# A relational graph layer: the gathers and the first coefficients of a node tile are begun under the last slots of the tile before, and the accumulators are zeroed by ScalarE

## The chip, the cores and the metric

The kernel runs on one core of one Trainium2 chip. The metric is the device time of one execution in microseconds (us); lower is better. TensorE is called PE, VectorE DVE, ScalarE ACT, GpSimd POOL and SyncE SP, as in the profile.

## What is computed

Two graph layers over 1250 nodes of 512 features and 21250 edges (sorted by destination). The first is four blocks of conditional layer norm, sparse attention and a two-layer perceptron. The second is the relational layer that this change is about:

```python
x = _layernorm(x + _L0_gnn_ref(...))                 # four attention blocks
# relational layer: 32 relations, 8 bases of 512 x 512
weight = jnp.einsum('rb,bio->rio', w_comp, bases)
h_rel  = jnp.einsum('ni,rio->rno', x, weight)
msg    = h_rel[etype, src] * norm
out    = jax.ops.segment_sum(msg, dst, num_segments=n_nodes) + h_bias
x = _layernorm(x + out)
```

Since the weight of a relation is a sum over 8 bases, the kernel does not form the messages. For each destination node n and each basis b it first sums `coef(edge, b) * x[src(edge)]` over the edges that end in n (into an accumulator), and then multiplies that sum by basis b.

## The kernel before

The relational stage is the last of the program, from about 2105 us on. The names of its parts:

- **Node tile.** The 1250 nodes are cut into NT = 10 tiles T of 125. The edges, sorted by destination, lie in chunks of 128; a tile reads SL = 20 consecutive chunks, called slots j = 0..19, from the chunk `first`, which is read out of a small table in memory (`entry`, L318 and L319, a register load). All four engines walk through the tiles and slots in the same order, and wait for each other by semaphores.
- **Gather** (POOL, `gather`, L554 to L566). An indirect DMA brings the 128 source rows of a slot into one of RG = 5 buffers `G`. The row numbers of five slots are converted at once (L558). A buffer is free when the slot five earlier has been multiplied (`rg_ps`, counted up by PE). The gathers of a tile are issued at L564.
- **Coefficients** (DVE, `offsets` L1343, `coefficients` L1348). For each block of four slots DVE makes a one-hot matrix of the destinations (L1354) and from it, times `coef`, the matrix `CO` of 128 columns a slot (L1358). `CO` has two buffers. `offsets` (L1345) is once a tile.
- **Slot** (PE, `slot`). Four fp32 matmuls of 128 x 128 x 128, `G` times `CO`, into PSUM bank j mod 4. It waits for its coefficients, its gather, and for the accumulate of the slot four earlier.
- **Accumulate** (DVE, L1372). The bank is added into the accumulator `YT[T % 3]` at a column that is loaded from a table. There are three accumulators of 128 x 4608 floats: YT[0] in `arena`, YT[1] and YT[2] in `hbuf`.
- **Product with the bases** (PE, `times_bases`). After each slot j = 4..19 of tile T, PE does two of the 32 matmuls (512 columns wide) of tile T - 1. So slots 0 to 3 have no such matmuls beside them. The 32 of the last tile stand alone at the end. When the last one of a tile is done, `rel_ps` is counted up.
- **Finish** (DVE and ACT, `finish`). Bias, layer norm and output of tile T - 2, after slot 7 of tile T. ACT does one square root in it (L735).
- **Extra slots.** Where a tile has more than 20 chunks, or a chunk spans more than 16 nodes, loops of extra slots follow behind slot 19 on POOL, PE and DVE, with trip counts from the table: three register loads (`x1`, `x2`, `xb`) and two branches on each engine. No tile of this input has any: the trace has no instruction of these loops.

At a tile's end POOL waits until slot 19 of the tile has been multiplied (`pool.wait_ge(s["rg_ps"], SL * T + SL)`), and goes on to the next tile only then. DVE makes offsets and the first coefficients of tile T + 1 behind the last accumulate of T and behind the extras. POOL zeroes the accumulators: YT[0] during the last attention block (L549), YT[1] and YT[2] between the gathers of tile 0 (L587), and from tile 2 to tile 8 that of tile T + 1 after five gathers of tile T (L590).

Of the kernel before, what the change touches and what calls it, by code (L numbers as in the profile page):

```python
# [11 lines left out]
ALU = mybir.AluOpType  # L12
ACT = mybir.ActivationFunctionType
AX = mybir.AxisListType

P = 128
ds = bass.ds
# [20 lines left out]
def graph_kernel(nc, A, out):  # L38
    N, D = A["x"].shape
    E = A["src"].shape[0]  # L40
    NB = A["L0_gnn_wq"].shape[0]
# [5 lines left out]
    NT = 10  # L47
# [28 lines left out]
    with ExitStack() as ctx:  # L76
# [110 lines left out]
        def bank(b, n=1):  # L187
            return ps[:, 512 * b:512 * (b + n)]
# [124 lines left out]

        FIRST, UNITS_BEFORE, UNITS, X1, X2, XBEFORE = range(TW)
        XMAX = NT * 8 * CH

        def entry(eng, w, c, hi=CW * CH):  # L318
            return eng.value_load(tabc[0:1, ds(TW * w + c, 1)], min_val=0, max_val=hi)  # L319
# [158 lines left out]
        def _(pool):  # L478
# [66 lines left out]
                pool.wait_ge(s["coef_done"], m + 1)  # L545

            pool.wait_ge(s["wo_ps"], NLN * (NB - 1) + LNQ["A", NT - 1] + 1)
            pool.memset(YT[0], 0.0).then_inc(s["yt_zero"], 1)  # L549
            pool.wait_ge(s["x1_out"], 16 * NT)  # L550
            pool.wait_ge(s["lnT_ready"], ln_base(NB))
            pool.wait_ge(s["tab_in"], 16)
# [14 lines left out]

            def extra_gathers(T, first, xbefore, trips, which):

                with pool.If(trips > 1), pool.Fori(1, trips) as k_:  # L570
                    c = nc.s_assert_within(first + ((k_ - 1) >> 3) + (SL if which else 0), 0, CHP - 1)
                    u = xbefore + k_
                    pool.wait_ge(s["rgx_ps"], u)
                    pool.tensor_copy(idxx[:, :], ed[:, 0, ds(c, 1)]).then_inc(s["rgx_idx"], 1)
                    pool.wait_ge(s["rgx_idx"], u)
                    pool.sem_inc(s["gate"], 1)
                    pool.indirect_dma_start(G[:, 0, :], None, x1_dram,
                                            bass.IndirectOffsetOnAxis(ap=idxx[:, 0:1], axis=0)
                                            ).then_inc(s["rgx_in"], 16)
                    pool.wait_ge(s["rgx_ps"], u + 1)  # L580

            for T in range(NT):
                first = entry(pool, T, FIRST, CH)
                for j in range(SL):
                    gather(T, j, first)
                    if T == 0 and j in (RG - 1, 2 * RG - 1):
                        pool.memset(YT[1 + j // RG], 0.0).then_inc(s["yt_zero"], 1)  # L587
                    if 2 <= T < NT - 1 and j == RG - 1:
                        pool.wait_ge(s["rel_ps"], T - 1)
                        pool.memset(YT[(T + 1) % 3], 0.0).then_inc(s["yt_zero"], 1)  # L590
                x1, x2, xb = entry(pool, T, X1, XMAX), entry(pool, T, X2, XMAX), entry(pool, T, XBEFORE, XMAX)
                pool.wait_ge(s["rg_ps"], SL * T + SL)
                extra_gathers(T, first, xb, x1, 0)
                extra_gathers(T, first, xb + x1 - 1, x2, 1)

# [17 lines left out]
        def _(act):  # L613
# [116 lines left out]
                            act.sem_inc(s["lnT_ready"], 1)  # L730

            for T in range(NT):
                act.wait_ge(s["rg_stats"], T + 1)
                act.activation(sd[:, 0:1], mv[:, 0, 1:2], ACT.Sqrt, bias=eps[0:TR]).then_inc(s["rg_std"], 1)  # L735

# [2 lines left out]
        def _(pe):  # L739
            def mm(o_, l_, r_, start=True, stop=True):  # L740
                return pe.matmul(o_, l_, r_, start=start, stop=stop)  # L741
# [256 lines left out]
            def extra_slots(xbefore, trips):  # L998

                with pe.If(trips > 1), pe.Fori(1, trips) as k_:  # L1000
                    u = xbefore + k_
                    pe.wait_ge(s["rgx_coef"], u)
                    pe.wait_ge(s["rgx_in"], 16 * u)
                    for k in range(KC):
                        last = mm(bank(6)[:, k * P:(k + 1) * P], G[:, 0, k * P:(k + 1) * P], COX[:, :])
                    last.then_inc(s["rgx_ps"], 1)
                    pe.wait_ge(s["rgx_acc"], u + 1)

            def times_bases(T, lo, hi):

# [10 lines left out]
                if hi == BS * KC:  # L1021
                    last.then_inc(s["rel_ps"], 1)

            pe.sem_inc(s["rgx_ps"], 1)
            share = -(-BS * KC // (SL - 4))
            for T in range(NT):
                for j in range(SL):
# [10 lines left out]
        def _(dve):  # L1038
# [65 lines left out]
            ch(dve.tensor_scalar(tA[0:W], cmB[0:W, 1, :], hi, lo, ALU.min, ALU.subtract))  # L1104
            ch(dve.tensor_tensor(tA[0:W], tA[0:W], tB[0:W], ALU.subtract))
            ch(dve.tensor_reduce(any_, tA[0:W], AX.X, ALU.max))
            ch(dve.tensor_scalar(any_, any_, WD - 0.5, 8.0, ALU.is_ge, ALU.mult))
            ch(dve.tensor_scalar(xone, n_, float(SL), any_, ALU.min, ALU.mult))
            ch(dve.tensor_scalar(xtwo, n_, float(SL), 0.0, ALU.subtract, ALU.max))
            ch(dve.tensor_scalar(xtwo, xtwo, 8.0, None, ALU.mult))  # L1110
            ch(dve.tensor_tensor(xsum_, xone, xtwo, ALU.add))
            dve.sem_inc(s["win_count"], 1)
            dve.wait_ge(s["win_prefix"], 1)
# [235 lines left out]
            def coefficients(T, b, first):  # L1349

                B = SL // 4 * T + b
                c = nc.s_assert_within(first + 4 * b, 0, CHP - 4)
                dve.wait_ge(s["rg_coef"], B) if B else None
                dve.tensor_tensor(OH, niota[:, :].unsqueeze(1).broadcast_to([P, 4, WD]),  # L1354
                                  nd[:, T % 2, ds(c, 4)].unsqueeze(2).broadcast_to([P, 4, WD]),
                                  ALU.is_equal).then_inc(s["rg_oh"], 1)
                dve.wait_ge(s["rg_oh"], B + 1)
                dve.tensor_tensor(CO[:, B % 2].rearrange("p j (b n) -> p j b n", b=BS),  # L1358
                                  OH.unsqueeze(2).broadcast_to([P, 4, BS, WD]),
                                  coef[:, ds(c, 4), :].unsqueeze(3).broadcast_to([P, 4, BS, WD]),  # L1360
                                  ALU.mult).then_inc(s["rg_coef"], 1)
# [12 lines left out]

            def extras(T, first, xbefore, trips, which):

                with dve.If(trips > 1), dve.Fori(1, trips) as k_:
                    c = nc.s_assert_within(first + ((k_ - 1) >> 3) + (SL if which else 0), 0, CHP - 1)
                    sub = (k_ - 1) & 7
                    u = xbefore + k_  # L1380
                    dve.wait_ge(s["rgx_ps"], u)
                    dve.wait_ge(s["rgx_acc"], u)
                    if which:
                        dve.tensor_scalar(unc, nd[:, T % 2, ds(c, 1)], -1.0e9, None, ALU.is_ge
                                          ).then_inc(s["rgx_unc"], 1)
                    else:
                        dve.tensor_scalar(unc, nd[:, T % 2, ds(c, 1)], 0.5 - WD, None, ALU.is_lt
                                          ).then_inc(s["rgx_unc"], 1)
                    dve.wait_ge(s["rgx_unc"], u)
                    dve.tensor_scalar(OHX, iota16[:, ds(T * TR + WD * sub, WD)], ed[:, 1, ds(c, 1)], unc,  # L1390
                                      ALU.is_equal, ALU.mult).then_inc(s["rgx_oh"], 1)
                    dve.wait_ge(s["rgx_oh"], u)
                    dve.tensor_tensor(COX.rearrange("p (b n) -> p b n", b=BS),
                                      OHX.unsqueeze(1).broadcast_to([P, BS, WD]),
                                      coef[:, ds(c, 1), :].rearrange("p o b -> p (o b)").unsqueeze(2
                                                                      ).broadcast_to([P, BS, WD]),
                                      ALU.mult).then_inc(s["rgx_coef"], 1)
                    dve.wait_ge(s["rgx_ps"], u + 1)
                    to = YT[T % 3][:, :, ds(WD * sub, WD)]
                    dve.tensor_tensor(to, to, bank(6).rearrange("p (r n) -> p r n", n=WD), ALU.add  # L1400
                                      ).then_inc(s["rgx_acc"], 1)
# [16 lines left out]
                dve.sem_inc(s["dve_rgt"], 1)  # L1418
                dve.wait_ge(s["out_ready"], T + 1)

            dve.sem_inc(s["rgx_acc"], 1)
            first = entry(dve, 0, FIRST, CH)
            offsets(0)
            coefficients(0, 0, first)
            for T in range(NT):
                for b in range(SL // 4):
                    if b < SL // 4 - 1:
                        coefficients(T, b + 1, first)
                    for j in range(4 * b, 4 * b + 4):
                        accumulate(T, j, first)  # L1430
                    if b == 1 and T >= 2:
                        finish(T - 2)
                x1, x2, xb = entry(dve, T, X1, XMAX), entry(dve, T, X2, XMAX), entry(dve, T, XBEFORE, XMAX)
                extras(T, first, xb, x1, 0)
                extras(T, first, xb + x1 - 1, x2, 1)
                if T < NT - 1:
                    first = entry(dve, T + 1, FIRST, CH)
                    offsets(T + 1)
                    coefficients(T + 1, 0, first)
            finish(NT - 2)  # L1440
            finish(NT - 1)

# [23 lines left out]
```

## Time and profile before

| | us |
|---|---|
| median of 3 runs | 2675.08 (2672.85 to 2681.23) |
| the profiled execution | 2676.25 |
| its span, first to last instruction | 2674.4 |
| relational stage: slot 0 of tile 0 starts | 2115.84 |
| slot 0 of tile 1 starts | 2154.18 |
| slot 0 of tile 9 starts | 2591.60 |
| its slot 19 and all products before the last tile's end | 2638.78 |
| the last tile's products end | about 2666.4 |

The span is what the instructions of the core cover. Starts are times from its first instruction. The engines' busy shares over the whole span are PE 88%, DVE 46%, ACT 26%, POOL 17%; they mix stages that have nothing in common, and ACT for instance is almost idle in the relational stage.

### The profile page before, as it was taken

To read this page: it belongs to the slowest core of one execution; us is meant where nothing else is said; L and a number is where in the kernel's file an instruction comes from. 1 tells how busy PE (TensorE), PEld (TensorE's weight loads), DVE (VectorE), ACT (ScalarE), POOL (GpSimd) and SP (SyncE) were. 2 spreads that over 40 slices of the span, in tenths; PEclk is the share of its full clock that TensorE was granted. 3 is DMA by queue.
4 is the path that set the end of the run, shared out by engine and by line. 5 is a ranking of instruction groups with operands and counts; after the bars stand their busy time and mean duration, and the time that the engine had idled before them with its cause. 6 is when DMAs were issued, how large, how long until landed. Compare 5 with 4: busy or idle time off the path is not lost. (4 is left out here: it accounts for less than half of the span.)

```text
span 2674.4 us, 37861 instructions
## 1 busy us (share of the span) xinstructions
PE 2365.0 (88%) x12852; PEld 1821.1 (68%) x12853; DVE 1232.4 (46%) x2585; ACT 697.9 (26%) x1015; POOL 466.9 (17%) x504
## 2 busy tenths in 40 slices
PE   1778599999989999998999998999999588899898
PEld 0677388886568888557888765888865455555564
DVE  7888644334543333555333455433345343443342
ACT  0111244442124444113444411444421000000000
POOL 5556550000000000000000000000000344443441
PEclk9988699999999999999999998999999799999999
DMA  1211010012000003000000300000051333433331
GB/s 23 85 28 29 3 15 12 12 45 67 20 25 12 4 12 99 19 22 21 12 12 0 108 16 25 13 12 12 30 176 42 116 106 102 114 105 87 98 116 43
DMA packets 84557, 126.72 MB, mean 47 GB/s; under 512 B 20233, under 2 KB 45867, under 8 KB 84249
## 3 DMA queue, kind: packets, MB, share of 16 engines
q1 hardware_dynamic: 63033, 71.78, 9.1%
q0 software_dynamic: 21376, 53.14, 7.5%
q8 instruction: 72, 1.18, 0.2%
q14 instruction: 76, 0.62, 0.1%
HBM read 109.10 MB, written 18.08 MB: 48 GB/s over the span
## 5 line engine op out<-in xcount | busy, mean ns | idle before, releaser
L741 PE MATMUL ps<-hbuf 128*125 128x125 bf16 (+2 forms) x5200 | 738.3, 299 | 129.7 <-DMA hbuf<-x_dram,idx 51.2
L741 PEld LDWEIGHTS ps<-hbuf 128*125 128x125 bf16 (+2 forms) x5200 | 653.8, 183 | 247.6 <-issue 101.3
L1264 DVE CUSTOM_DVE_ANT_0 hbuf<-ps,arena 125x1250 f32<-125x1250 f32 x160 | 233.4, 1459 | 335.2 <-PE ps L741 335.2
L658 ACT ACTIVATE hbuf<-hbuf,small 125x1250 f32<-125x1250 f32 x160 | 214.2, 1339 | 340.7 <-DVE small L1269 340.7
L549 POOL MEMSET arena<- 128x4608 f32 x1 | 3.9, 3940 | 1652.2 <-PE ps L741 1652.2
L741 PE MATMUL ps<-y_hi,w_hi 128*128 128x500 f32 (+1 forms) x576 | 213.5, 371 | 12.9 <-DVE y_lo L1193 10.7
L564 POOL DMA_INDIRECT hbuf<-x_dram,idx x200 | 191.3, 956 | 173.6 <-PE ps L741 117.5
L670 ACT ACTIVATE hbuf<-ps 125x1250 f32<-125x1250 f32 x160 | 194.6, 1216 | 45.3 <-PE ps L903 44.4
L741 PE MATMUL ps<-y_hi,w_lo 128*128 128x500 f32 (+1 forms) x576 | 205.6, 357 | 0.0
L741 PE MATMUL ps<-y_lo,w_hi 128*128 128x500 f32 (+1 forms) x576 | 205.6, 357 | 0.0
L903 PEld LDWEIGHTS ps<-ident,hbuf 125*125 125x125 f32 x1600 | 196.9, 188 | 6.7
L903 PE MATMUL ps<-ident,hbuf 125*125 125x125 f32 x1600 | 200.4, 272 | 0.0
L741 PE MATMUL ps<-arena,hbuf 128*125 128x512 f32 x384 | 182.9, 599 | 0.0
L538 POOL DMA_INDIRECT cfg<-in_L_gnn_w_comp,cfi x168 | 170.8, 1017 | 64.9 <-issue 47.6
L1372 DVE TENSOR_TENSOR hbuf<-hbuf,ps 128x512 f32 x120 | 82.6, 689 | 176.3 <-PE ps L741 166.8
L741 PE MATMUL ps<-hbuf,w 128*128 128x250 f32 x640 | 146.4, 388 | 11.9 <-ACT hbuf L609 11.9
L735 ACT ACTIVATE small<-small 125x1 f32<-125x1 f32 x10 | 3.0, 295 | 564.6 <-DVE small L1411 564.6
L741 PEld LDWEIGHTS ps<-hbuf,w 128*128 128x128 f32 x640 | 123.8, 196 | 34.9 <-ACT hbuf L609 20.1
L1239 DVE SCALAR_TENSOR_TENSOR qk_lo<-ps,bqk,qk_hi 128x500 fp32r<-128x500 f32 (+1 forms) x96 | 58.0, 646 | 194.1 <-ACT qk_hi L643 193.9
L741 PE MATMUL ps<-w,arena 128*125 128x512 f32 x320 | 145.3, 597 | 0.0
L741 PE MATMUL ps<-w,hbuf 128*125 128x512 f32 x320 | 143.9, 592 | 0.0
L741 PEld LDWEIGHTS ps<-y_hi,w_hi 128*128 128x128 f32 x576 | 110.7, 192 | 33.3 <-issue 12.2
(183 smaller groups left out, 2872.4 us busy)
## 6 DMA issues: line engine op xcount, KB each, us to landing
xs<-x_dram SPq DMA_DIRECT2D x4, 2500.0 KB
x_dram<-xs SPq DMA_DIRECT2D x40, 250.0 KB
w<-in_L_gnn_m_w SPq DMA_DIRECT2D x8, 1024.0 KB
arena<-in_L_gnn_bases SPq DMA_DIRECT2D x8, 1024.0 KB, 13.6
hbuf<-in_L_gnn_wq SPq DMA_DIRECT2D x16, 256.0 KB
hbuf<-in_L_gnn_wk SPq DMA_DIRECT2D x16, 256.0 KB
hbuf<-in_L_gnn_wv SPq DMA_DIRECT2D x16, 256.0 KB
w<-in_L_gnn_wo SPq DMA_DIRECT2D x4, 1024.0 KB
```

The source lines that it names most:

```text
L538: pool.indirect_dma_start(cfg[:, j, :], None, A["L1_gnn_w_comp"], bass.IndirectOffsetOnAxis(ap=cfi[:, j:j + 1], axis=0)).then_inc(s["cf_in ...
L549: pool.memset(YT[0], 0.0).then_inc(s["yt_zero"], 1)
L564: pool.indirect_dma_start(G[:, r, :], None, x1_dram, bass.IndirectOffsetOnAxis(ap=idx[:, q % 2, r:r + 1], axis=0)).then_inc(s["rg_in%d" % ...
L658: act.activation(S[0:TR, t % 2], S[0:TR, t % 2], ACT.Exp, bias=nmx[:, t:t + 1], scale=SCALE, accum_out=den[:, t:t + 1]).then_inc(s["exped" ...
L670: act.activation(PT[0:TR, q % 2, :, u * TR:(u + 1) * TR], ps_t3[0:TR, :, 0:TR], ACT.Copy).then_inc(s["pt_ready"], 1)
L735: act.activation(sd[:, 0:1], mv[:, 0, 1:2], ACT.Sqrt, bias=eps[0:TR]).then_inc(s["rg_std"], 1)
L741: return pe.matmul(o_, l_, r_, start=start, stop=stop)
L903: last = pe.transpose(ps_t3[0:TR, k, 0:TR], S[0:TR, t % 2, k * TR:(k + 1) * TR], ident[0:TR, 0:TR])
L1239: last = dve.scalar_tensor_tensor(qk_lo[:, m, c], src, bqk[:, m:m + 1], qk_hi[:, m, c].bitcast(F32), ALU.add, ALU.subtract)
L1264: dve.tensor_tensor_reduce(out=S[0:TR, t % 2], in0=ps_s[0:TR, 0:N], in1=Lb[:, t, :], scale=1.0, scalar=-3.0e38, op0=ALU.add, op1=ALU.max, ...
L1372: dve.tensor_tensor(to, to, bank(j % 4).rearrange("p (r n) -> p r n", n=WD), ALU.add).then_inc(s["rg_acc"], 1)
```

## The change

Four things change, all in the relational stage.

1. POOL's wait for slot 19 of the tile goes inside the branch that is taken only where there are extra slots. Without extras POOL runs on into the next tile's gathers, each of which still waits for its own buffer.
2. DVE's `offsets(T + 1)` stands before block 2 (slots 8 to 11) of tile T, and `coefficients(T + 1, 0)` at the head of block 4, ahead of the accumulates of slots 16 to 19. The loads and branches of the extras stay behind the last accumulate.
3. The accumulators are zeroed by ACT with a Copy out of a bf16 tile of zeros, 4608 elements wide: YT[0] when all products of the last attention block are done (`wo_ps`), YT[1] and YT[2] when `xs` is complete (`x1_ready`), and from then on that of tile T + 3 when the product of tile T is done. POOL has no memset left in the stage.
4. The extras' loops are nested (a trip is a chunk, with an inner loop of 8 for the pieces), with counts and start values of their semaphores to match. No tile here runs them.

```diff
@@ gpsimd
-            pool.wait_ge(s["wo_ps"], NLN * (NB - 1) + LNQ["A", NT - 1] + 1)
-            pool.memset(YT[0], 0.0).then_inc(s["yt_zero"], 1)
...
-                with pool.If(trips > 1), pool.Fori(1, trips) as k_:
...
+                with pool.If(trips > 1):
+                    pool.wait_ge(s["rg_ps"], SL * T + SL)
+                    with pool.Fori(1, trips) as k_:
...
                     gather(T, j, first)
-                    if T == 0 and j in (RG - 1, 2 * RG - 1):
-                        pool.memset(YT[1 + j // RG], 0.0).then_inc(s["yt_zero"], 1)
-                    if 2 <= T < NT - 1 and j == RG - 1:
-                        pool.wait_ge(s["rel_ps"], T - 1)
-                        pool.memset(YT[(T + 1) % 3], 0.0).then_inc(s["yt_zero"], 1)
                 x1, x2, xb = entry(pool, T, X1, XMAX), entry(pool, T, X2, XMAX), entry(pool, T, XBEFORE, XMAX)
-                pool.wait_ge(s["rg_ps"], SL * T + SL)
@@ scalar
+            def zero_yt(T):
+                act.activation(YT[T % 3].rearrange("p r n -> p (r n)").rearrange("p (a c) -> p a c", c=512),
+                               zeros[:, :].unsqueeze(1).broadcast_to([P, KC * BS * YW // 512, 512]), ACT.Copy
+                               ).then_inc(s["yt_zero"], 1)
+
+            act.wait_ge(s["wo_ps"], NLN * NB)
+            zero_yt(0)
+            act.wait_ge(s["x1_ready"], NT)
+            zero_yt(1)
+            zero_yt(2)
             for T in range(NT):
+                if T + 3 < NT:
+                    act.wait_ge(s["rel_ps"], T + 1)
+                    zero_yt(T + 3)
                 act.wait_ge(s["rg_stats"], T + 1)
@@ vector
                 for b in range(SL // 4):
+                    if b == 2 and T < NT - 1:
+                        following = entry(dve, T + 1, FIRST, CH)
+                        offsets(T + 1)
                     if b < SL // 4 - 1:
                         coefficients(T, b + 1, first)
+                    elif T < NT - 1:
+                        coefficients(T + 1, 0, following)
                     for j in range(4 * b, 4 * b + 4):
                         accumulate(T, j, first)
...
                 if T < NT - 1:
-                    first = entry(dve, T + 1, FIRST, CH)
-                    offsets(T + 1)
-                    coefficients(T + 1, 0, first)
+                    first = following
```

**POOL at the end of a tile.** The rows below are instructions in program order, with the semaphores that they wait for; `tabc` is the table of `entry`. First before, behind the last gather of a tile: the last of the three register loads, then the branch of the first extras.

```order
L319 TENSOR_LOAD tabc
L319 ISA x2
L570 COMPARE_AND_BRANCH [waits rg_ps]
L570 UNCONDITIONAL_BRANCH
L570 ISA
```

The same place in the changed kernel:

```order
L319 TENSOR_LOAD tabc
L319 ISA x2
L568 COMPARE_AND_BRANCH
L570 UNCONDITIONAL_BRANCH [waits rg_ps]
L570 ISA
```

The wait has moved from the branch itself, which every tile passes, to the first instruction inside it.

**Zeroing.** Before, POOL in tile 2: the load of `first`, the conversion of five row numbers, five gathers, the memset, and the next conversion.

```order
L319 TENSOR_LOAD tabc
L319 ISA x2
L558 ISA
L558 COPY idx<-ed 128x5
L564 DMA hbuf<-x_dram,idx 128x512 [waits rg_idx,rg_ps]
L564 DMA hbuf<-x_dram,idx 128x512 [waits rg_ps] x4
L590 MEMSET arena 128x4608 [waits rel_ps]
L558 ISA
L558 COPY idx<-ed 128x5
```

In the changed kernel ACT, behind the last attention block (YT[0], then YT[1] and YT[2], then that of tile 3 and the square root of tile 0):

```order
L728 ACTIVATE arena<-zeros 128x4608 [waits wo_ps]
L728 ACTIVATE hbuf<-zeros 128x4608 [waits x1_ready]
L728 ACTIVATE hbuf<-zeros 128x4608
L728 ACTIVATE arena<-zeros 128x4608 [waits rel_ps]
L742 ACTIVATE small<-small 125x1 [waits rg_stats]
```

No gather stands behind a memset any more; on ACT a square root stands behind each zeroing.

**DVE at the start of a tile.** Before, behind the last branch of the extras: the load of `first`, `offsets` (L1345), the coefficients of block 0 and those of block 1 (L1354 and L1358 each).

```order
L1377 COMPARE_AND_BRANCH
L1377 UNCONDITIONAL_BRANCH
L319 TENSOR_LOAD tabc
L319 ISA x2
L1345 SCALAR_TENSOR_TENSOR w<-clo,ed 128x188
L1354 ISA
L1354 TENSOR_TENSOR hbuf<-niota,w 128x64
L1358 ISA
L1358 TENSOR_TENSOR hbuf<-hbuf,coef 128x512
L1354 ISA
L1354 TENSOR_TENSOR hbuf<-niota,w 128x64
L1358 ISA
```

In the changed kernel, behind the same branch (L1361 and L1365 are the coefficients, L1372 and L1379 the accumulate's load and addition):

```order
L1384 COMPARE_AND_BRANCH
L1384 UNCONDITIONAL_BRANCH
L1361 ISA
L1361 TENSOR_TENSOR hbuf<-niota,w 128x64
L1365 ISA
L1365 TENSOR_TENSOR hbuf<-hbuf,coef 128x512
L1372 ISA
L1372 TENSOR_LOAD w
L1372 ISA x2
L1379 ISA
L1379 TENSOR_TENSOR hbuf<-hbuf,ps 128x32x16
```

Of the coefficients only those of block 1 are left here, and the first accumulate stands right behind them. PE's order of matmuls is the same in both kernels.

## Rows read from the trace of the kernel before

**Rows 1.** Windows of PE, tile 9 and sum of tiles 1-9: length, PE busy, PEclk.

```profile
2591.60:2638.78 47.18, 47.18 (x225) 0.96 0.38 111
sum 484.60, PE 433.72; mean PE 48.19
```

**Rows 2.** Waits of PE, 2202 to 2600 us: total, times, longest.

```profile
PE ps L741 <- DVE hbuf L1358: 26.7, 7, 3.9
PE ps L741 <- DMA hbuf<-x_dram,idx: 19.3, 8, 2.9
PE ps L741 <- issue: 5.0, 4, 4.1
```

**Rows 3.** Timeline, tile 3 to tile 4: start, length, what, idle before.

```profile
2309.44 1.05 PE L741 MATMUL ps<-hbuf 128*128 128x128 f32 x8
...
2312.57 0.96 POOL L564 DMA_INDIRECT hbuf<-x_dram,idx  x1 [0.83 <-POOL idx L558]
...
2313.92 0.35 DVE L1345 SCALAR_TENSOR_TENSOR w<-clo,ed 128x188 f32<-128x188 f32 x1 [2.59 <-issue]
...
2314.80 0.69 DVE L1358 TENSOR_TENSOR hbuf<-hbuf,coef 128x512 f32<-128x512 f32 x1
...
2316.03 5.39 PE L741 MATMUL ps<-hbuf 128*128 128x128 f32 x32 [3.82 <-DVE hbuf L1358]
...
2318.80 3.96 POOL L590 MEMSET hbuf<- 128x4608 f32 x1
...
2324.09 0.97 POOL L564 DMA_INDIRECT hbuf<-x_dram,idx  x1 [0.81 <-POOL idx L558]
...
2327.46 1.16 PE L741 MATMUL ps<-hbuf 128*128 128x128 f32 x8 [2.91 <-DMA hbuf<-x_dram,idx]
```

**Rows 4.** Timeline, gathers and memset of tile 0 on POOL.

```profile
2109.70 1.01 POOL L564 DMA_INDIRECT hbuf<-x_dram,idx  x1 [0.80 <-POOL idx L558]
...
2115.72 3.95 POOL L587 MEMSET hbuf<- 128x4608 f32 x1
...
2131.48 0.97 POOL L564 DMA_INDIRECT hbuf<-x_dram,idx  x1 [0.81 <-POOL idx L558]
...
2138.47 0.96 POOL L564 DMA_INDIRECT hbuf<-x_dram,idx  x1 [0.81 <-PE ps L741]
```

**Rows 5.** Timeline of PE, tile 0 and slot 0 of tile 1.

```profile
2115.84 7.12 PE L741 MATMUL ps<-hbuf 128*128 128x128 f32 x40 [18.66 <-DMA hbuf<-x_dram,idx]
...
2146.43 2.05 PE L741 MATMUL ps<-hbuf 128*128 128x128 f32 x16 [0.42 <-DMA hbuf<-x_dram,idx]
2154.18 2.05 PE L741 MATMUL ps<-hbuf 128*128 128x128 f32 x8 [5.70 <-DMA hbuf<-x_dram,idx]
```

**Rows 6.** Windows of 1 us of PE: length, busy (instructions), PEclk.

```profile
2066.00:2067.00 1.00, 0.24 (x1) 1.00 0.00 0
...
2317.00:2318.00 1.00, 1.00 (x7) 0.50 0.71 197
2320.00:2321.00 1.00, 1.00 (x9) 1.00 0.59 193
```

**Rows 7.** Timeline of PE, a wait in the last attention block.

```profile
2066.76 0.43 PE L741 MATMUL ps<-stack,condS 102*125 102x512 bf16 x1 [1.21 <-ACT hbuf L710]
```

**Rows 8.** Timeline of PE, edge counting: two register loads; the same with a loop's branch.

```profile
92.75 0.83 PE L741 MATMUL ps<-zeros 128*125 128x512 bf16 x3 [0.63 <-issue]
...
108.76 0.83 PE L741 MATMUL ps<-zeros 128*125 128x512 bf16 x3 [1.04 <-issue]
```

**Rows 9.** Timeline of PE, tile 9: its first product behind slots 0 to 4.

```profile
2597.94 1.88 PE L741 MATMUL ps<-arena,hbuf 128*125 128x512 f32 x4
2599.66 0.61 PE L741 MATMUL ps<-hbuf 128*128 128x128 f32 x4
```

**Rows 10.** Page, costliest groups: two activations of ACT.

```profile
L670 ACT ACTIVATE hbuf<-ps 125x1250 f32<-125x1250 f32 x160 | 194.6, 1216 | 45.3 <-PE ps L903 44.4
L735 ACT ACTIVATE small<-small 125x1 f32<-125x1 f32 x10 | 3.0, 295 | 564.6 <-DVE small L1411 564.6
```

More of the change, by code:

```diff
@@ L315, in graph_kernel @@
         FIRST, UNITS_BEFORE, UNITS, X1, X2, XBEFORE = range(TW)
-        XMAX = NT * 8 * CH
+        XMAX = NT * CH
         def entry(eng, w, c, hi=CW * CH):
@@ L568, in extra_gathers @@
             def extra_gathers(T, first, xbefore, trips, which):
-                with pool.If(trips > 1), pool.Fori(1, trips) as k_:
[L571 to L580, printed above, removed]
+                with pool.If(trips > 1):
+                    pool.wait_ge(s["rg_ps"], SL * T + SL)
+                    with pool.Fori(1, trips) as k_:
+                        c = nc.s_assert_within(first + (k_ - 1) + (SL if which else 0), 0, CHP - 1)
+                        u = xbefore + k_
+                        pool.wait_ge(s["rgx_ps"], 8 * u)
+                        pool.tensor_copy(idxx[:, :], ed[:, 0, ds(c, 1)]).then_inc(s["rgx_idx"], 1)
+                        pool.wait_ge(s["rgx_idx"], u)
+                        pool.sem_inc(s["gate"], 1)
+                        pool.indirect_dma_start(G[:, 0, :], None, x1_dram,
+                                                bass.IndirectOffsetOnAxis(ap=idxx[:, 0:1], axis=0)
+                                                ).then_inc(s["rgx_in"], 16)
+                        pool.wait_ge(s["rgx_ps"], 8 * u + 8)
             for T in range(NT):
@@ L1000, in extra_slots @@
                 with pe.If(trips > 1), pe.Fori(1, trips) as k_:
[L1001 to L1007, printed above, removed]
+                    with pe.Fori(0, 8) as sub:
+                        u = 8 * (xbefore + k_) + sub
+                        pe.wait_ge(s["rgx_in"], 16 * (xbefore + k_))
+                        pe.wait_ge(s["rgx_coef"], u)
+                        for k in range(KC):
+                            last = mm(bank(6)[:, k * P:(k + 1) * P], G[:, 0, k * P:(k + 1) * P], COX[:, :])
+                        last.then_inc(s["rgx_ps"], 1)
+                        pe.wait_ge(s["rgx_acc"], u + 1)
             def times_bases(T, lo, hi):
@@ L1022, in times_bases @@
                     last.then_inc(s["rel_ps"], 1)
-            pe.sem_inc(s["rgx_ps"], 1)
+            pe.sem_inc(s["rgx_ps"], 8)
             share = -(-BS * KC // (SL - 4))
@@ L1106, in _ @@
             ch(dve.tensor_reduce(any_, tA[0:W], AX.X, ALU.max))
-            ch(dve.tensor_scalar(any_, any_, WD - 0.5, 8.0, ALU.is_ge, ALU.mult))
+            ch(dve.tensor_scalar(any_, any_, WD - 0.5, None, ALU.is_ge))
             ch(dve.tensor_scalar(xone, n_, float(SL), any_, ALU.min, ALU.mult))
             ch(dve.tensor_scalar(xtwo, n_, float(SL), 0.0, ALU.subtract, ALU.max))
-            ch(dve.tensor_scalar(xtwo, xtwo, 8.0, None, ALU.mult))
             ch(dve.tensor_tensor(xsum_, xone, xtwo, ALU.add))
@@ L1375, in extras @@
             def extras(T, first, xbefore, trips, which):
[L1377 to L1380, printed above, removed]
+                with dve.If(trips > 1), dve.Fori(1, trips) as k_, dve.Fori(0, 8) as sub:
+                    c = nc.s_assert_within(first + (k_ - 1) + (SL if which else 0), 0, CHP - 1)
+                    u = 8 * (xbefore + k_) + sub
                     dve.wait_ge(s["rgx_ps"], u)
@@ L1419, in finish @@
                 dve.wait_ge(s["out_ready"], T + 1)
-            dve.sem_inc(s["rgx_acc"], 1)
+            dve.sem_inc(s["rgx_acc"], 8)
+            for name in ("rgx_unc", "rgx_oh", "rgx_coef"):
+                dve.sem_inc(s[name], 7)
             first = entry(dve, 0, FIRST, CH)
```

## Prediction

> **What bounds the kernel now.** I read the relational stage alone, since the change touches nothing before it. In the windows by tile, PE is busy for 433.72 of the 484.60 us from slot 0 of tile 1 to the last product beside tile 9's slots [rows 1], so PE sets the pace and the question is what its other 50.9 us wait for. The list of waits answers: 26.7 us at seven tile starts, 19.3 us for gathers, 5.0 us "issue", of which 4.1 is an eighth tile start [rows 2]. That makes 30.8 us at eight starts (tiles 2 to 9), 3.85 each.
>
> The timeline shows how one arises. Slot 19 of tile 3 ends at 2309.44 + 1.05 = 2310.49, and the products behind it at 2316.03 - 3.82 = 2312.21. POOL, which waited for slot 19, issues the first gather of tile 4 at 2312.57; slot 0 starts 3.46 us later. DVE had its first coefficients at 2314.80 + 0.69 = 2315.49 [rows 3]. So the view names DVE, but the gather's landing ended this wait; both must go for PE to start earlier. Then POOL's memset of 3.96 us stands between the fifth and the sixth gather: the sixth is issued at 2324.09 and slot 5 waits 2.91 us for it [rows 3].
>
> Tile 9 is the clean case: no memset in it, 47.18 us, PE busy throughout [rows 1]. Nine such tiles make 424.6, so 60.0 of the 484.60 us is above it: 30.8 of starts, 19.3 of landings, and 9.9 left. PE's busy time alone is 9.1 above (433.72 - 424.6). PE works slower there: PEclk is 0.50 behind the start's wait, 1.00 three microseconds later [rows 6].
>
> **The new tile boundary, step by step.** Let t be the end of slot 19.
>
> *POOL.* The gathers of slots 0 to 4 of the next tile are now issued as slots 15 to 19 free their buffers, the last at about t + 0.3. At 3.46 us to landing [rows 3] it is there at t + 3.8. POOL's loads and branches lie in its waits for PE.
>
> *PE.* Its products end at t + 1.72 (2312.21 - 2310.49). Then come three register loads and two branches, which no view shows alone here, because the old wait covered them. The nearest rows are in the counting stage: two loads make a gap of 0.63, and with a loop's branch 1.04 [rows 8]. So a load is about 0.31 and a taken branch 0.41; 3 x 0.31 + 2 x 0.41 = 1.75. From below, if PE's sequencer runs ahead over branches, 0.63 to 0.9; from above 3.82, the whole old gap [rows 3]. I take 1.75, because it is built from PE's own rows. Slot 0 starts at t + 3.47.
>
> *DVE.* Its last accumulate ends at 2313.92 - 2.59 = 2311.33, t + 0.84. The 2.59 us holds four loads and two branches [rows 3]; one load moves away, leaving 2.3. One block's coefficients take 2315.49 - 2314.27 = 1.22 [rows 3]. So the first accumulate starts near t + 4.6 and ends near t + 5.3. Slot 4 is the first to need it and the coefficients of block 1.
>
> *Slots 0 to 3.* At the full clock two bare slots took 2.05 us [rows 5], so four take 4.1. In tile 9 slot 5 starts at 2599.66, the pace from there to 2638.78 is 39.12 / 15 = 2.61 a slot, so slot 4 started at 2597.05, and slots 0 to 3 took 5.45 [rows 1, 9]. The difference, 1.35, is the slow clock. Does the clock fall in a gap of 1.75? A gap of 1.21 us left it at 1.00 [rows 6, 7]; gaps of 3.8 did not; the slot-5 gaps of 2.7 to 2.9 leave it up in some tiles and not in others (9.1 us of slower work in the sum above holds both). I take it that 1.75 leaves it up. A tile is then 47.18 - 1.35 = 45.8 long.
>
> *Covers.* Slot 4 starts at t + 3.47 + 4.1 = t + 7.6, so DVE is 2.3 early. The gather of slot 5 goes out when slot 0 ends, t + 4.5, and lands near t + 8.2; slot 5 comes at t + 10.2, 2.0 later. If a cover is overrun, each us of it costs one us in each of eight tiles.
>
> *Zeroing.* ACT takes 295 ns for 1 element and 1216 for 1250 [rows 10], 0.74 ns an element; 4608 make 3.7 us, or 4.5 by plain proportion. YT[0] can begin before gather 0, which waits for a copy of the same data to reach memory: done by 2109.70 + 4.5 = 2114.2, ahead of slot 0 at 2115.84 [rows 4, 5]. Later ones start at t + 1.7 and are needed a tile afterwards, some 49 us. Finish's square root is queued behind: DVE asks for it behind slot 7, after t + 15, and ACT is free at t + 6.2. Cost: nothing.
>
> *Moved DVE work.* Offsets and one coefficient block move to where DVE waits 1.9 us a slot; PE keeps its 2.61. Cost: nothing. The extras' new loops do not run.
>
> **Tile 0 and the start of tile 1.** Both memsets go. Gather 5 needs slot 0 multiplied, 2115.84 + 7.12/5 = 2117.3, and goes out near 2117.6; gather 9 waits for slot 4, 2122.96 [rows 5]. With the conversion, gather 10 is at 2125.1. Five gathers take 2138.47 - 2131.48 = 6.99 [rows 4], so slot 15 is at 2132.1, and tile 1's first would be at 2139.1; its loads and branches (four and two, 2.0 at PE's prices) stand in front here, as POOL has no wait to hide them: 2141.1, landing 2144.6. Before it was 2154.18 [rows 5]. Gain 9.6. POOL, not PE, sets this tile, and PE enters tile 1 after some 3 us without work, so I keep 47.2 for tile 1.
>
> **The sum.** Tile 1: 47.2. Tiles 2 to 9: 8 x (1.75 + 45.8) = 380.4. Together 427.6 against 484.60 [rows 1]: 57.0 less. That is 16.8 at starts (30.8 - 14.0), 19.3 of landings, 10.8 of slots 0 to 3, and 10.1 of PE's other slower work. With tile 0's 9.6 it is 66.6. The last products and the finish behind them stay. Span 2674.4 - 66.6 = 2607.8; the profiled execution has 1.85 outside its span (2676.25), which gives 2609.7; the median of the runs is 1.2 lower, so I predict **2608.5 us**.
>
> **The rivals.**
> - *The clock falls at each start all the same.* For it: gaps of 2.7 us did it in part. Against: 1.21 did not [rows 7]. Then slots 0 to 3 keep their 5.45: 8 x 1.35 = 10.8 back, 2619. Chance 0.18. Its example waits for DMA, as this kernel did; no row here has a gap of 1.75.
> - *PE's own loads and branches were under the old wait and take as long as it.* For it: DVE spends 2.59 us on four loads and two branches [rows 3]. Against: PE's price of 0.63 for two [rows 8]. At the upper end of 3.8 the starts stay as they were, clock and all: 8 x 2.05 + 10.8 = 27 back, 2636; at DVE's price (2.3) only 4 back. Chance of more than 2.8 us: 0.10. The Trainium skill, "Runtime: NRT & Kernel Launch", section "Instruction fetch mechanics", says that a taken branch may have to wait for instructions to be fetched; no trace here shows such a fetch apart, and its time would be this rival's.
> - *A new wait at slot 4 or 5*, DVE's coefficients or the gather, late by more than the 2 us of cover. An overrun of 2 us costs 16, 2625. Chance 0.05.
> - *Slower than before: the zeroing holds up the accumulates.* If a zeroing took Z instead of 3.7 us, the accumulate of slot 0 in tiles 3 to 9 would be late by Z - 49; to eat 66.6 us Z must pass 49 + 66.6/7 = 58.5 us, fifteen times what ACT's rows give. Chance 0.01.
> - *It does nothing measurable*: all that is freed goes into waits just as long. The order shows the wait gone from the path and rows name no other holder. Chance 0.01.
>
> My forecast keeps 0.65.
>
> **How the numbers follow.** Within the likeliest case PE's gap may be 0.63 (9.0 us less, 2599.5) or 2.3 (4.4 more, 2613), and tile 0 may give 3 less or more: its own range is 2597 to 2616. The range takes in the clock's rival and the wait's (2619, 2625) and stops short of 2636 plus its spread: 2597 to 2632. About 0.3%, 8 us, is what a measurement of this kernel can tell from no change; every case but the last two lies far beyond it: faster 0.97, same 0.01, slower 0.02.
>
> **What the profile after would show.** Right: PE's wait before slot 0 at 1 to 2.3 us, put down to "issue"; no wait at slot 5; tile starts 47.5 us apart; PEclk 1.00 across them; tile 1 at about 2144.6; ACT's zeroings of 3.7 to 4.5 us. Wrong would be: a gap near 3.8 with the gathers long landed (PE's branches); half clock behind a short gap; a wait for DVE at slot 4; a zeroing that reaches into the next tile but one.

## The result: 2589.61 us against 2677.34, ratio 0.967

| | before | changed |
|---|---|---|
| median of 4 runs, us | 2677.34 (2672.85 to 2681.23) | 2589.61 (2584.97 to 2594.19) |
| profiled execution: own time | 2676.25 | 2584.97 |
| its span | 2674.4 | 2582.8 |
| slot 0 of tile 0 starts | 2115.84 | 2108.27 |
| tile 0, slot 0 to slot 0 of tile 1 | 38.34 | 28.88 |
| tiles 1 to 9, to the start of the last products | 484.60 | 410.01 |
| the stage, sum of the last two | 522.94 | 438.89 |

The ratio is 0.9674, 95% interval 0.9657 to 0.9691; 87.7 us less at the medians. I predicted 2608.5 and a range of 2597 to 2632: the direction was right, the gain of 66.6 us too small, and the time lies below the range.

The spans differ by 91.6 us, of which 7.6 lie ahead of the stage, where the change does nothing. Slot 0 of tile 0 starts anywhere from 2108.27 to 2121.92 us in the profiles shown below, with no relation to what was edited. So I read the stage's length, from slot 0 of tile 0 to the start of the last tile's products. In three profiles of the changed kernel it is 438.89, 439.40 and 438.38 us. The change is worth 84.05 us there in the first pair of profiles.

The windows of PE by tile, as [rows 1] (length; PE busy; PEclk; DMA share; GB/s), now tiles 1, 2, 9 and the sum:

```profile
2137.15:2184.06 46.91, 45.63 (x224) 1.00 0.43 124
2184.06:2229.36 45.30, 45.30 (x226) 1.00 0.44 123
...
2501.67:2547.16 45.49, 45.49 (x226) 1.00 0.36 99
sum 410.01, PE 408.53; mean PE 45.39
```

PE is busy for 408.53 of 410.01 us at PEclk 1.00, where it was busy for 433.72 of 484.60 at 0.91 to 0.97. It does the same matmuls, so its own busy time fell by 25 us. Most of that is clock: length times (1 - PEclk), summed over the nine windows of before, is about 23 us. Part of the rest is only how rows are cut: where PE waits, a group's row reaches past the time at which the next one could have started. The waits of PE from tile 1's first product on, where [rows 2] held 51 us:

```profile
PE ps L748 <- DMA hbuf<-x_dram,idx: 0.2, 1, 0.2
```

The timeline at the start of tile 2 answers to [rows 3]. L728 is the zeroing, L1361 and L1365 the coefficients of block 1, L562 a gather, L1379 an accumulate:

```profile
2181.45 1.05 PE L748 MATMUL ps<-hbuf 128*128 128x128 f32 x8
2182.35 1.88 PE L748 MATMUL ps<-arena 128*125 128x512 f32 x4
...
2182.78 0.95 POOL L562 DMA_INDIRECT hbuf<-x_dram,idx  x1 [1.67 <-PE ps L748]
2183.74 0.20 POOL L556 CAST idx<-ed 128x5 int32 x1
2184.06 4.63 PE L748 MATMUL ps<-hbuf 128*128 128x128 f32 x40
2184.26 4.05 ACT L728 ACTIVATE arena<-zeros 128x4608 f32<-128x4608 bf16 x1 [77.36 <-PE ps L748]
2185.08 0.23 DVE L1361 TENSOR_TENSOR hbuf<-niota,w 128x64 f32<-128x64 f32 x1 [1.74 <-issue]
...
2185.90 1.10 POOL L562 DMA_INDIRECT hbuf<-x_dram,idx  x1 [1.97 <-PE ps L748]
2186.45 0.69 DVE L1379 TENSOR_TENSOR hbuf<-hbuf,ps 128x512 f32 x1 [0.28 <-issue]
...
2188.53 1.88 PE L748 MATMUL ps<-arena,hbuf 128*125 128x512 f32 x4
```

PE goes from the products of the old tile to slot 0 of the new one with no idle time at all, and slots 0 to 4 come at (2188.53 - 2184.06) / 5 = 0.894 us each. The gather of slot 4 leaves at 2182.78, that of slot 5 at 2185.90. The prediction's wait of 1.75 us is missing at tiles 2 to 9. One like it is there at one place only, the start of tile 1:

```profile
2137.15 2.02 PE L748 MATMUL ps<-hbuf 128*128 128x128 f32 x16 [1.68 <-DVE arena L1379]
```

### The profile page after: what moved, and what is told of

It reads as the page before. It is cut to its first block and busy times, and to the rows that moved or that the text cites. A ratio compares the mean times of both kernels' runs of the same rounds, so it can differ in the third digit from the quotient of the medians.

```text
span 2582.8 us, 37856 instructions
## 1 busy us (share of the span) xinstructions
PE 2331.5 (90%) x12852; PEld 1795.8 (70%) x12853; DVE 1229.2 (48%) x2584; ACT 738.4 (29%) x1025; POOL 427.9 (17%) x494
## 5 line engine op out<-in xcount | busy, mean ns | idle before, releaser
L748 PE MATMUL ps<-hbuf 128*125 128x125 bf16 (+2 forms) x5200 | 714.4, 293 | 73.6 <-DVE hbuf L1146 32.6
L748 PEld LDWEIGHTS ps<-hbuf 128*125 128x125 bf16 (+2 forms) x5200 | 632.8, 177 | 185.9 <-issue 82.6
L556 POOL CAST idx<-ed 128x5 int32 x40 | 8.1, 203 | 1714.6 <-DMA x_dram<-xs 1701.5
L562 POOL DMA_INDIRECT hbuf<-x_dram,idx x200 | 193.3, 967 | 218.1 <-PE ps L748 180.6
L1379 DVE TENSOR_TENSOR hbuf<-hbuf,ps 128x512 f32 x120 | 82.7, 689 | 125.4 <-PE ps L748 111.8
L748 PE MATMUL ps<-qk_lo,qk_hi 128*125 128x512 f32 (+1 forms) x480 | 130.4, 380 | 0.0
```

Of the source, the lines that this page charges most:

```text
L556: pool.tensor_copy(idx[:, q % 2, :], ed[:, 0, ds(first + j, RG)]).then_inc(s["rg_idx"], 1)
L562: pool.indirect_dma_start(G[:, r, :], None, x1_dram, bass.IndirectOffsetOnAxis(ap=idx[:, q % 2, r:r + 1], axis=0)).then_inc(s["rg_in%d" % ...
L1379: dve.tensor_tensor(to, to, bank(j % 4).rearrange("p (r n) -> p r n", n=WD), ALU.add).then_inc(s["rg_acc"], 1)
```

## The experiments

All edits are to the changed kernel unless the text says otherwise. "Back" is counted from its stage of 439 us.

**Scale.** The changed kernel again, in two of the three groups of runs.

> The changed kernel once more, as the scale for the others of this call: 2589.6 us plus or minus 5, relational stage (slot 0 of tile 0 to the last tile's slot 19) 438.9 us as in its first profile, with no wait of TensorE at the starts of tiles 2 to 9.

2590.62 us (2588.44 to 2592.97), ratio to before 0.9676 (0.9660 to 0.9692), stage 439.40.

> The changed kernel a third time, as the scale for the others of this call: 2590 us; stage from slot 0 of tile 0 to the last tile's products 439 us.

2592.71 us (2590.21 to 2599.34), ratio 0.9688 (0.9668 to 0.9708), stage 438.38.

**1. POOL's wait alone is put back.**

```diff
                 x1, x2, xb = entry(pool, T, X1, XMAX), ...
+                pool.wait_ge(s["rg_ps"], SL * T + SL)
                 extra_gathers(T, first, xb, x1, 0)
```

> POOL waits for slot 19 again at each tile's end; all else as changed. Theory (the landing of the next tile's first gather ended the old wait): gather 0 leaves 2.1 us after slot 19 as before and lands 3.4 us later, so TensorE waits about 3.8 us at each of nine starts, and slots 0 to 3 run 1.9 us longer at the lower clock: about 51 us back, 2641. Rival (the list of waits is right that DVE's coefficients ended it): nothing back, 2590.

2645.38 us (2639.09 to 2651.26), ratio 0.9874 (0.9853 to 0.9895); stage 493.59, 54 us back. The timeline at the start of tile 3:

```profile
2251.45 0.96 POOL L562 DMA_INDIRECT hbuf<-x_dram,idx  x1 [0.81 <-POOL idx L556]
2251.97 0.23 DVE L1362 TENSOR_TENSOR hbuf<-niota,w 128x64 f32<-128x64 f32 x1 [1.73 <-issue]
...
2254.89 5.38 PE L749 MATMUL ps<-hbuf 128*128 128x128 f32 x32 [3.77 <-issue]
```

The coefficients of block 0 have long been there; the rows show DVE at block 1's. Slot 0 starts 2254.89 - 2251.45 = 3.44 us after the gather is issued, and PE has waited 3.77, as in [rows 3]. So the landing of the first gather ended the old wait, although the list of waits named DVE. The rival, that nothing comes back, fell.

**2. DVE's offsets and first coefficients alone are put back.**

```diff
-                    if b == 2 and T < NT - 1:
-                        following = entry(dve, T + 1, FIRST, CH)
-                        offsets(T + 1)
...
-                    elif T < NT - 1:
-                        coefficients(T + 1, 0, following)
...
-                    first = following
+                    first = entry(dve, T + 1, FIRST, CH)
+                    offsets(T + 1)
+                    coefficients(T + 1, 0, first)
```

> Offsets and the first coefficients stand behind the last accumulate again; all else as changed. Theory: DVE has the coefficients 5.1 us after slot 19, so TensorE waits about 3.4 us at nine starts and loses 1.9 us each to the lower clock: about 48 us back, 2638; either wait alone holds nearly all of the start. Rival (the gather alone mattered): nothing back, 2590.

2628.52 us (2623.98 to 2629.78), ratio 0.9821 (0.9804 to 0.9837); stage 475.08, 36 us back. The starts of tiles 2 to 5:

```profile
2193.29 6.36 PE L748 MATMUL ps<-hbuf 128*128 128x128 f32 x40 [2.98 <-DVE hbuf L1365]
2243.46 4.73 PE L748 MATMUL ps<-hbuf 128*128 128x128 f32 x40 [2.99 <-DVE hbuf L1365]
2292.33 6.36 PE L748 MATMUL ps<-hbuf 128*128 128x128 f32 x40 [3.31 <-DVE hbuf L1365]
2342.81 4.73 PE L748 MATMUL ps<-hbuf 128*128 128x128 f32 x40 [3.29 <-DVE hbuf L1365]
```

Here the row's releaser is the true one. I expected 3.4 us each and 48 in all: the waits are 3.0 to 3.3 at tiles 2 to 9 (5.05 at tile 1), and the clock fell at only half of these eight starts, which the lengths show: five slots in 6.36 us or in 4.73. PEclk is 0.50 two microseconds into the first of these rows (2195 to 2197) and 1.00 at the same place of the second (2245 to 2247). Each of the two waits alone thus holds most of the old start; both had to go.

**3. The kernel before with only the zeroing moved to ACT** (POOL and DVE in the old order). This asks whether experiments 1 and 2 add up.

```diff
@@ the kernel before, gpsimd
-            pool.memset(YT[0], 0.0).then_inc(s["yt_zero"], 1)
...
-                        pool.memset(YT[1 + j // RG], 0.0).then_inc(s["yt_zero"], 1)
...
-                        pool.memset(YT[(T + 1) % 3], 0.0).then_inc(s["yt_zero"], 1)
@@ scalar: zero_yt and its waits as in the change
```

> The kernel before with only the zeroing moved to ACT; POOL's wait and DVE's order as before. Theory (of gather and coefficients the later one sets each start): the same as the changed kernel with POOL's wait put back, 2645. Rival (the two are additive, 55 and 38 us on top of 2590): 2683, not faster than before.

2644.14 us (2637.47 to 2647.59), ratio 0.9875 (0.9850 to 0.9899); stage 490.99. That is experiment 1's time: with the gather late, late coefficients cost nothing more. The two are not additive, the later one sets the start. The zeroing alone is worth 522.9 - 491.0 = 32 us of stage.

**4. The zeroing alone is put back on POOL.**

```diff
                     gather(T, j, first)
+                    if T == 0 and j in (RG - 1, 2 * RG - 1):
+                        pool.memset(YT[1 + j // RG], 0.0).then_inc(s["yt_zero"], 1)
+                    if 2 <= T < NT - 1 and j == RG - 1:
+                        pool.wait_ge(s["rel_ps"], T - 1)
+                        pool.memset(YT[(T + 1) % 3], 0.0).then_inc(s["yt_zero"], 1)
```

(and YT[0] as in the kernel before; ACT zeroes nothing).

> Accumulators zeroed by POOL between the gathers again; all else as changed. Theory: the memset of 4.0 us behind gather 4 sends gather 5 at 6.2 us after slot 19, it lands at 9.6, slot 5 is due at 7.9: a wait of about 1.7 us in tiles 2 to 8, 12 us, and about 6 us in tile 0: 2608. Rival (the memset is hidden once the gathers run ahead): 2590.

2616.45 us (2612.25 to 2620.99), ratio 0.9769 (0.9749 to 0.9788); stage 463.82, 25 us back. The timeline in tile 3:

```profile
2249.95 3.94 POOL L592 MEMSET hbuf<- 128x4608 f32 x1 [0.57 <-PE ps L747]
...
2254.83 0.97 POOL L564 DMA_INDIRECT hbuf<-x_dram,idx  x1 [0.81 <-PE ps L747]
...
2258.18 1.16 PE L747 MATMUL ps<-hbuf 128*128 128x128 f32 x8 [2.12 <-DMA hbuf<-x_dram,idx]
```

The row that needs care is the first: the memset starts as soon as `rel_ps` lets it, and all gathers behind it stand still for 3.94 us. Slot 5 waits 2.1 to 2.3 us in each of tiles 2 to 8, 15.3 in all, and tile 0 is 5.7 us longer (34.62 against 28.88). Behind two of these waits, in tiles 2 and 5, the clock fell (PEclk 0.97 over the tile, 1.00 in the others) and the tile is 1.6 us longer still. The mechanism is the predicted one. The wait is about 0.5 us longer than 1.7, because the memset itself waits 0.57 us for `rel_ps`, that is for the last product that PE does beside the tile before: the gather of slot 5 leaves 6.7 us after slot 19 (2254.83 - 2248.16), not 6.2.

**5. More register loads on PE's queue at a tile's end**, three, six or nine of them behind the three that are there. What they load is not used.

```diff
                 x1, x2, xb = entry(pe, T, X1, XMAX), entry(pe, T, X2, XMAX), entry(pe, T, XBEFORE, XMAX)
+                for more in range(3):        # 6, 9
+                    entry(pe, T, X1, XMAX)
                 extra_slots(xb, x1)
```

> Three more register loads on TensorE's queue behind each tile's own three; all else as changed. Theory A (the sequencer runs ahead of the array: loads and branches take about 1.7 us and just fit under the last two products, 1.72 us): three more loads of 0.31 stand uncovered, about 0.9 us at each of nine starts, 8 us, 2598. Rival B (the loads cost TensorE nothing wherever they stand): 2590, no wait at a start.

> Nine more register loads on TensorE's queue at each tile's end. Theory A: 2.8 us uncovered at each of nine starts, 25 us, and the lower clock behind some of them (0 to 1.9 us each): 2615 to 2632. Rival B: 2590.

> Six more register loads on TensorE's queue at each tile's end. Theory A, with the size that the kernels with three and nine loads gave (0.63 us a load, cover at tiles 2 to 9 3.7 us longer than at tile 1): waits of 5.5 us at tile 1 and 1.8 at tiles 2 to 9, stage 439 + 3.8 + 14.4 = 457 us, the clock mostly up behind 1.8 us. Rival (the cover is the last two products alone, 1.72 us): 3.8 at each, 473.

| loads added | median, us | ratio (95%) | stage | wait at tile 1 | waits at tiles 2 to 9 |
|---|---|---|---|---|---|
| 0 | 2590.62 | 0.9676 (0.9660 to 0.9692) | 439.40 | 1.69 | none |
| 3 | 2596.52 | 0.9700 (0.9684 to 0.9717) | 442.42 | 3.59 | none |
| 6 | 2615.37 | 0.9762 (0.9741 to 0.9782) | 462.04 | 5.58 | 1.71 to 1.98 |
| 9 | 2644.96 | 0.9881 (0.9864 to 0.9897) | 489.99 | 7.38 | 3.65 to 3.87 |

Two rows each of the kernels with six and with nine, the starts of tiles 2 and 5, and of tiles 2 and 3:

```profile
2198.69 4.70 PE L748 MATMUL ps<-hbuf 128*128 128x128 f32 x40 [1.71 <-issue]
...
2340.66 6.33 PE L748 MATMUL ps<-hbuf 128*128 128x128 f32 x40 [1.88 <-issue]
```

```profile
2200.47 6.33 PE L748 MATMUL ps<-hbuf 128*128 128x128 f32 x40 [3.66 <-issue]
2251.31 4.70 PE L748 MATMUL ps<-hbuf 128*128 128x128 f32 x40 [3.68 <-issue]
```

At tile 1, where PE has come slot by slot behind the gathers, each load shows in full: (7.38 - 1.69) / 9 = 0.63 us. At tiles 2 to 9 the first three added loads show nothing, and six or nine show 3.7 to 3.8 us less than at tile 1 (5.58 - 1.82 and 7.38 - 3.71, with the mean of the eight waits). So PE's loads and branches run while its array still works on what was issued ahead, and this cover is 3.7 us longer at tiles 2 to 9 than at tile 1. I had expected it to be the last two products, 1.72 us: that theory ("just fits") fell with three loads, which added 0 at tiles 2 to 9 where I expected 0.9 (the time came near the expected 2598 all the same, mostly by the 1.9 us at tile 1 and the spread of the runs). It missed nine loads as well: 2644.96 against 2615 to 2632, because a load costs 0.63 us and not 0.31. Rival B fell with six and nine. The size taken from three and nine gave 1.8 for six, and 1.7 to 2.0 was measured. The stage with six was 5 us longer than the 457 that I expected: I had left out the ninth wait, 1.70 us ahead of the last tile's products, one fall of the clock, 1.63, and 0.16 us at each of nine starts, because the products' row ahead of a wait lasts 1.88 us, where the next slot otherwise starts 1.72 us after them. Why the cover is 3.7 us longer at tiles 2 to 9, beyond PE's having waited for gathers in tile 0, isn't shown.

**6. PE's loads and branches left out.** The kernel leaves out PE's part of the extra slots; this input has none.

```diff
-                x1, x2, xb = entry(pe, T, X1, XMAX), entry(pe, T, X2, XMAX), entry(pe, T, XBEFORE, XMAX)
-                extra_slots(xb, x1)
-                extra_slots(xb + x1 - 1, x2)
```

> TensorE's register loads and branches for extra slots are left out (this input has no extra slots). Theory A: they are covered at tiles 2 to 9, and cost only at tile 1, where no products stand ahead of them: TensorE's wait of 1.7 us there shrinks to about 0.6 (the gather's landing): 1 us, 2589, no change that can be told. Rival (they still cost their 1.75 us at each start, hidden in the rows of the matmuls): 2576.

2595.40 us (2592.02 to 2597.71), ratio 0.9689 (0.9672 to 0.9705), not to be told from the changed kernel; stage 437.95, 1.4 less than 439.40. The 14 us that I had charged for them are not there. At tile 1 PE's wait shrinks from 1.7 to 0.69 us, as expected, and what is left is the gather's landing, 3.38 us behind its issue:

```profile
2146.32 0.96 POOL L562 DMA_INDIRECT hbuf<-x_dram,idx  x1 [0.81 <-POOL idx L556]
...
2149.70 1.13 PE L748 MATMUL ps<-hbuf 128*128 128x128 f32 x8 [0.69 <-issue]
```

**7. Tile 0: one conversion of row numbers a tile instead of four.**

```diff
-                if r == 0:
-                    pool.tensor_copy(idx[:, q % 2, :], ed[:, 0, ds(first + j, RG)]).then_inc(s["rg_idx"], 1)
+                if j == 0:
+                    pool.tensor_copy(idx[:, T % 2, :], ed[:, 0, ds(first, SL)]).then_inc(s["rg_idx"], 1)
```

> POOL converts the row numbers of a whole tile at once instead of five at a time. Theory (POOL's cadence sets tile 0, 7.0 us for five gathers of which 0.75 is the conversion): tile 0 about 2.3 us shorter, stage 436.7 us, 2588. Rival (DVE's accumulates set tile 0 as well): 439, no change.

2590.12 us (2587.57 to 2591.75), ratio 0.9672 (0.9654 to 0.9689); stage 438.86. A gain of 2 us could not be told by these times; the stage and the length of tile 0 show none. The windows of tile 0, of the changed kernel and of this one (PE, PEld, DVE, ACT, POOL busy):

```profile
2108.27:2137.15 28.88, 23.21 (x160) 20.81 (x161) 17.51 (x29) 0.00 (x0) 19.22 (x23) 0.93 0.63 179
```

```profile
2110.88:2139.99 29.11, 24.08 (x160) 22.62 (x161) 17.49 (x29) 0.00 (x0) 17.74 (x20) 0.85 0.61 176
```

POOL has 1.5 us less to do and the tile is no shorter (28.88, 29.15 and 28.56 us in the changed kernel's three profiles). The last accumulates, in DVE's timeline of this kernel, come close behind each other:

```profile
2135.99 0.69 DVE L1379 TENSOR_TENSOR arena<-arena,ps 128x512 f32 x1 [0.24 <-issue]
2136.91 0.69 DVE L1379 TENSOR_TENSOR arena<-arena,ps 128x512 f32 x1 [0.23 <-DVE arena L1379]
2137.83 0.69 DVE L1379 TENSOR_TENSOR arena<-arena,ps 128x512 f32 x1 [0.23 <-DVE arena L1379]
2138.76 0.69 DVE L1379 TENSOR_TENSOR arena<-arena,ps 128x512 f32 x1 [0.23 <-DVE arena L1379]
```

At the tile's end DVE adds one slot every 0.92 us. But PE still waits for gathers in this tile, once for 1.93 us where the changed kernel's first profile has no wait above 0.98, and PEclk was 0.85 instead of 0.93. One late gather can hide a gain of 2.3 us, so what holds tile 0 stays open.

**8. Three small edits together:** that of experiment 7, the last two base loads only after the fifth gather has landed, and PE's trip counts loaded ahead of slot 10.

```diff
+            sp.wait_ge(s["rg_in4"], 16)
             for b in range(early, BS):
                 sp.dma_start(bases[:, b], ...)
```

> As the kernel with one conversion a tile, and the last two base loads are issued only when the fifth gather has landed, and TensorE loads its three trip counts before slot 10 instead of behind slot 19. Theory: the first gather lands 2.7 us earlier (3.4 instead of 6.1 us), tile 1 starts about 1 us earlier: 2584. Rival (the base loads now run beside tile 0's gathers and delay those instead): 2588 or more.

2591.58 us (2587.63 to 2595.42), ratio 0.9672 (0.9653 to 0.9691): no faster. In PE's timeline the gain and its loss stand a few rows apart:

```profile
2117.58 5.51 PE L749 MATMUL ps<-hbuf 128*128 128x128 f32 x32 [15.94 <-DMA hbuf<-x_dram,idx]
...
2130.78 9.84 PE L749 MATMUL ps<-hbuf 128*128 128x128 f32 x64 [3.70 <-DMA hbuf<-x_dram,idx]
```

The first gather comes 2.7 us earlier, as expected (15.94 against the 18.66 of [rows 5]). But a later gather then lands late, a wait of 3.70 us, while the 2 MB of bases move: they are issued at 2123.27, and in the window 2127 to 2131 the DMA engines' share is 1.01 at 360 GB/s. The stage from slot 0 on is 440.04 us. The rival was right. The third edit did shorten PE's wait at tile 1, to 0.75 us. No version tried here beats the changed kernel by more than a measurement can tell.

## Why the prediction fell short

**Right.** POOL's wait, DVE's late coefficients and POOL's memset held what I had read there: with all gone, 0.2 us is left of the waits of 30.8 and 19.3, and the clock's part came back too. Experiments 1 to 4 show each cause. ACT's zeroing takes 4.04 us, within the 3.7 to 4.5 of the prediction, and delays nobody. DVE and the gather of slot 5 were in time. None of the rivals came true. (The rival "slower" has chance 0.01 and the last line 0.02; nothing hangs on it.)

**Wrong, the first step: "Then come three register loads and two branches ... = 1.75".** The term of 8 x 1.75 = 14.0 us in the sum measured zero. The work is there and costs even more than I thought, 0.63 us a load (experiment 5), but it lies under PE's own earlier matmuls: three loads more add no wait, and leaving all of it out gives nothing back at tiles 2 to 9 (experiments 5 and 6). Two errors made the step. I took the gap of 0.63 for two loads [rows 8] as a price, when a gap is only the part of a price that stands uncovered: at 0.63 each, two loads are 1.27. And I took that part over to a place where PE has more work issued ahead. I had named the lower end ("if PE's sequencer runs ahead") but set it at 0.63, not at zero, and this cut the range at 2597; with zero it would have begun 5 us lower, and below that the next term was needed.

**Wrong, the second step: "four take 4.1".** [rows 5] has two slots in 2.05 us. The length of such a group reaches to the end of its last matmul, which is longer than the distance from one start to the next. Five slots now start 0.894 apart, so four take 3.58. The tile is 45.39 us on average ((410.01 - 46.91) / 8), not 45.8: 3.3 us in eight tiles. The same step made the slow clock too cheap, 1.35 us a start, where the experiments have 1.63 (6.33 - 4.70). The trace of before would have given it, in the distance from slot 19 of tile 3 to the product behind it, 0.89 us:

```profile
2310.33 1.88 PE L741 MATMUL ps<-arena,hbuf 128*125 128x512 f32 x4
```

The slot starts at 2309.44 [rows 3].

**The sum again.** Predicted 427.6 for tiles 1 to 9, measured 410.01: 17.6 less, of which 14.0 is the boundary, 3.3 the bare slots, 0.3 tile 1. With tile 0 (0.1 the other way) the stage saved 84.05 instead of 66.6. At the medians the kernel saved 87.7; the remaining 3.7 us are inside the spread of the runs, and in the other two groups of runs the medians are 84.8 and 87.5 us apart.

**Right by luck in part: tile 0.** It was to save 9.6 us and saved 9.46 (38.34 - 28.88), but two errors cancel. I charged POOL 2.0 us for its loads and branches ahead of tile 1's first gather. The rows of the changed kernel show the gather of slot 19, the conversion and that gather:

```profile
2130.47 0.95 POOL L562 DMA_INDIRECT hbuf<-x_dram,idx  x1 [0.30 <-issue]
2131.43 0.47 POOL L556 CAST idx<-ed 128x5 int32 x1
2132.70 0.96 POOL L562 DMA_INDIRECT hbuf<-x_dram,idx  x1 [0.81 <-POOL idx L556]
```

From gather to gather it is 2.23 us, against 1.96 across a conversion inside the tile (2123.50 to 2125.46): 0.3 us, not 2.0. So the gather lands near 2132.70 + 3.4 = 2136.1, about 1.0 us before slot 0 starts at 2137.15. What ends PE's wait there is its own loads and branches, which I had left out of this place: without them tile 1 starts 27.78 us after slot 0 of tile 0 instead of 28.88, at the gather's landing (experiment 6). "POOL, not PE, sets this tile" thus does not hold for its end; for its middle, experiment 7 leaves it open.

**The clock rival.** By the Trainium skill's page "TensorE: Matmul & The Clock Gate", section "HAM oscillation — how this bites in real kernels", a wait for DMA in each round of a loop can slow every restart. The waits of its example are longer than the 1.75 us that this rival priced, so it spoke for the rival less than I made of it. There was no stall left at tiles 2 to 9, so it could not come true here; the experiments with stalls agree with the rule in part. Of eight starts each, five slots took 6.3 instead of 4.7 us, which is the lower clock, at one with waits of 1.7 to 2.0 us, at four with 3.0 to 3.3, and at six with 3.65 to 3.87. The changed kernel's single wait of 1.68 us, at tile 1, left PEclk at 1.00 in one profile; in the second, five slots behind 1.69 took 6.33, and in the third, behind 1.67, 6.44. So "a gap of 1.75 leaves it up" was not safe either: it was never put to the test at the eight starts, because the gap was not there.

## What to carry to other kernels

- A gap ahead of an engine's next instruction is what is left uncovered of the queue's own work, not its price. Before charging register loads or branches at a boundary, ask how much the array still has to do; the honest lower end is zero.
- Read a step's cost from start to start inside a group, not from the group's length.
- Where two late inputs meet at one start, each alone can hold nearly the whole wait, and the list of waits may name the wrong one. Check the distance from issue to landing against the start.

## What the runs showed of the hardware

- PE's register loads from a table in on-chip memory (SBUF) cost 0.63 us each at tile 1 (1.69, 3.59, 5.58, 7.38 us of wait for 3, 6, 9 and 12 loads) and nothing up to six of them at tiles 2 to 9. POOL's four loads and two branches between tile 0 and tile 1 added 0.3 us.
- One slow stretch of clock costs five bare slots 1.63 us (6.33 against 4.70), and the length of a wait alone does not settle it: waits of 2.98 and 3.31 us brought the clock down, waits of 2.99 and 3.29 us one tile later did not (experiment 2).
- A 128 x 4608 fp32 zeroing takes ACT 4.04 us and POOL 3.94 to 3.96: the gain is in the queue that it leaves, not in the engine that does it.
